# Aggregation rows gathered in place, statistics one job earlier, one more bias laid by ScalarE

## What was changed

The target's x rows of the aggregation are gathered straight into `orow`, where the result takes their place, and are no longer held in the ring `gs`: 22 blocks are gathered among the message steps, more at their end, the rest within the aggregation. The ring of gathered messages grows from 4 to 7 steps. In edge steps no statistics are taken in the last job: a message step takes two pairs in job 3, an aggregation step two in job 0; the side tasks of message steps move from job 3 to the last. The first aggregation pair of each step is seeded by ScalarE from `bias_agg`, so that its matmul with the ones goes. Of the 20 groups of five sort lanes VectorE makes two and GpSimd the others (five and 15 before), and the tile types are counted over partitions, with one more small transpose.

```diff
-ASLOTS, ATILES = 4, 4
+ASLOTS, ATILES = 7, 4
...
+AHEAD0, AHEAD = 7, 2
...
+SEEDED_EDGES = (0,)
...
-GTILES = 34
-AGG_X = (18, 22, 26, 0)
-AGG_M = (4, 8, 12, 30)
+GTILES = MSLOTS * MTILES
+AGG_M = (0, 4, 8, 12, 16, 20, 24)
...
-                        seeds, is_dense and pair in SEEDED[st.kind])
+                        seeds, pair in SEEDED[st.kind] if is_dense else st.kind == AGG and pair in SEEDED_EDGES)
...
+        bias_agg = sb("bias_agg", [P, 2, F])
...
+        lanes = pre("lanes", [P, RING, P])
+        tiles1 = pre("tiles1", [P, RING, TILES])
+        under_sort = taken[0]
...
-        orow = sb("orow", [P, pl.FULL, F])
+        orow = sb("orow", [P, BLOCKS, F])
+        ROW = 4 * F
+        START = cdiv(taken[0], 2 * ROW) * 2
+        assert START < BLOCKS and BLOCKS % 2 == 0
+        free_after_sort = BLOCKS - START + under_sort // ROW
+
+        def place(b):
+
+            return (b + START) % BLOCKS
...
-            return c % 4 == 3
+            return c % 8 == 7
...
         def edge_x(st, q):
-            return gs[:, st.gx + 2 * q:st.gx + 2 * q + 2, :]
-
-        def stores_in(slots):
-
-            return [(u, 16 * sum(1 for i in range(MSTEPS) if i % MSLOTS == u)) for u in slots]
+            if st.kind == MSG:
+                return gs[:, st.gx + 2 * q:st.gx + 2 * q + 2, :]
+            b = place(st.nth * ATILES + 2 * q)
+            return orow[:, b:b + 2, :]
...
             def gather_x(st):
-                into = g_in if st.kind == MSG else a_in
-                first = 0 if st.kind == MSG else TILES
-                for k in range(st.edge_tiles):
-                    c = first + st.nth * st.edge_tiles + k
+                for k in range(MTILES):
+                    c = st.nth * MTILES + k
                     G.indirect_dma_start(
                         out=gs[:, st.gx + k, :], out_offset=None, in_=x[:, :],
-                        in_offset=bass.IndirectOffsetOnAxis(ap=gidx[:, c:c + 1], axis=0)).then_inc(into[st.slot], 16)
+                        in_offset=bass.IndirectOffsetOnAxis(ap=gidx[:, c:c + 1], axis=0)).then_inc(g_in[st.slot], 16)
+
+            def gather_block(b):
+
+                G.indirect_dma_start(
+                    out=orow[:, place(b), :], out_offset=None, in_=x[:, :],
+                    in_offset=bass.IndirectOffsetOnAxis(ap=gidx[:, TILES + b:TILES + b + 1], axis=0)
+                ).then_inc(a_in[b // ATILES], 16)
 
             def gather_m(st):
                 for k in range(ATILES):
@@ -434,26 +466,33 @@
                 st = pl.step(s)
                 wait(pool, m_out[st.slot], 16 * st.turn)
                 gather_x(st)
-
-
-            pool.wait_ge(s_turned, 3)
-            for t, under in enumerate(((3,), (4,), (), (0,))):
-                for u, count in stores_in(under):
-                    pool.wait_ge(m_out[u], count)
-                pool.sem_inc(fetches, 1)
-                gather_x(pl.step(AGG0 + t))
-            for u, count in stores_in((1, 2)):
-                pool.wait_ge(m_out[u], count)
+                if st.nth == AHEAD0 - 1:
+                    pool.wait_ge(s_turned, 3)
+                    pool.sem_inc(fetches, 1)
+                if st.nth >= AHEAD0:
+                    for b in range(AHEAD * (st.nth - AHEAD0), AHEAD * (st.nth + 1 - AHEAD0)):
+                        gather_block(b)
+            for b in range(AHEAD * (MSTEPS - AHEAD0), free_after_sort):
+                gather_block(b)
+            fetched = free_after_sort
+            for u in range(MSLOTS):
+                pool.wait_ge(m_out[u], 16 * sum(1 for i in range(MSTEPS) if i % MSLOTS == u))
             pool.sem_inc(fetches, 1)
             for t in range(ASLOTS):
                 gather_m(pl.step(AGG0 + t))
-            for s in range(AGG0, ROOT0 - ASLOTS):
-                pool.wait_ge(fin_e, last_edge(pl.step(s)))
-                pool.sem_inc(fetches, 1)
-                gather_x(pl.step(s + ASLOTS))
-                gather_m(pl.step(s + ASLOTS))
-
             pool.wait_ge(s_need, 1)
+            pool.wait_ge(s_weights, 1)
+            pool.wait_ge(fin_e, last_edge(pl.step(BRIDGE0 - 1)))
+            pool.sem_inc(fetches, 1)
+            for s in range(AGG0, ROOT0):
+                if s >= AGG0 + 1 and s - 1 + ASLOTS < ROOT0:
+                    pool.wait_ge(fin_e, last_edge(pl.step(s - 1)))
+                    pool.sem_inc(fetches, 1)
+                    gather_m(pl.step(s - 1 + ASLOTS))
+                for b in range(fetched, min(fetched + ATILES, BLOCKS)):
+                    gather_block(b)
+                fetched = min(fetched + ATILES, BLOCKS)
+
             for b in range(pl.FULL):
...
-                A.activation(psO[j.n % PSLOTS][:, :, :], bias_two[:, :, :], ACT.Copy).then_inc(seeds, 1)
+                A.activation(psO[j.n % PSLOTS][:, :, :], (bias_agg if j.agg else bias_two)[:, :, :], ACT.Copy).then_inc(seeds, 1)
...
-                        landed = g_in[st.slot] if st.kind == MSG else a_in[st.slot]
-                        dve.wait_ge(landed, 16 * st.edge_tiles * (st.turn + 1))
+                        if st.kind == MSG:
+                            dve.wait_ge(g_in[st.slot], 16 * MTILES * (st.turn + 1))
+                        else:
+                            dve.wait_ge(a_in[st.nth], 16 * ATILES)
...
             def types_of_tiles():
-                qb = iota_f[0:1, 0:TILES].rearrange("a (r q) -> a r q", r=1).broadcast_to([1, R - 1, TILES])
-                eb = total[0:1, 3, 0:R - 1].rearrange("a (r q) -> a r q", q=1).broadcast_to([1, R - 1, TILES])
-                link(V.tensor_tensor(begun[:, :, :], qb, eb, ALU.is_ge))
-                link(V.tensor_reduce(tile_type[:, :], begun[:, :, :].rearrange("a r q -> a q r"), AX_X, ALU.add))
+                dve.wait_ge(s_line, 1)
+                link(V.tensor_copy(line_f[:, :], line_i[:, :]))
+                link(V.tensor_scalar(begun[:, :], total[:, 3, 0:R - 1], line_f[:, 0:1], None, ALU.is_le))
+                to_pe(V.tensor_reduce(tile_col[:, :], begun[:, :], AX_X, ALU.add))
 
             def pack_types():
+                from_pe()
+                link(V.tensor_copy(tile_type[:, :], psP[0:1, 0:TILES]))
...
-                    n = min(2, pl.FULL - j.tile)
-                    V.scalar_tensor_tensor(out=orow[:, j.tile:j.tile + n, :], in0=psO[v][:, 0:n, :], scalar=0.0,
-                                           in1=edge_x(st, j.pair)[:, 0:n, :], op0=ALU.max, op1=ALU.add).then_inc(fin_e, 1)
+                    rows2 = edge_x(st, j.pair)
+                    V.scalar_tensor_tensor(out=rows2, in0=psO[v][:, :, :], scalar=0.0, in1=rows2,
+                                           op0=ALU.max, op1=ALU.add).then_inc(fin_e, 1)
+
+            def clear_lane():
+                dve.wait_ge(s_btwo, 64)
+                V.memset(bias_agg[0:1, :, :], 0.0).then_inc(s_lane0, 1)
...
-                    pieces = list(all_pairs(far))
+                    pieces = iter(all_pairs(far))
                     for i, j in enumerate(st.jobs):
+                        last = i == len(st.jobs) - 1
                         split(pl.job(j.n + 1))
                         if i == 1 and after_edges:
                             scales(nxt)
                         if j.dense or st.kind == MSG:
                             finish(j)
-                        if i < len(pieces):
-                            bn(far, pieces[i:i + 1] if i < len(st.jobs) - 1 else pieces[i:])
+                        if not last:
+                            many = 2 if i == (0 if st.kind == AGG else 3) else 1
+                            bn(far, [q for _, q in zip(range(many), pieces)])
                         if j.dense and st.kind == AGG:
                             finish(pl.job(j.n - 1))
                         if i == 2 and nxt.kind == AGG:
                             select(nxt)
-                        if i == 3 and st.kind == MSG and st.nth in msg_tasks:
+                        if last and st.kind == MSG and st.nth in msg_tasks:
                             msg_tasks[st.nth]()
...
+            def turn_types():
+                from_dve()
+                nc.tensor.transpose(psP[0:1, 0:TILES], tile_col[0:TILES, :], ident[0:TILES, 0:TILES]).then_inc(s_pp, 1)
```

More of the change, by code:

```diff
@@ L1 @@
+import math
 from contextlib import ExitStack
@@ L75, in __init__ @@
         self.slot, self.turn = self.nth % ring, self.nth // ring
-        self.gx = MTILES * self.slot if self.kind == MSG else AGG_X[self.slot]
+        self.gx = MTILES * self.slot
         self.gm = AGG_M[self.slot % ASLOTS]
@@ L139, in build @@
         early = ExitStack()
+        taken = [0]
         def pre(name, shape, dt=F32):
+            taken[0] += cdiv(math.prod(shape[1:]) * (2 if dt == BF16 else 4), 64) * 64
             return early.enter_context(nc.sbuf_tensor(name, shape, dt))
@@ L185, in build @@
         hT_b = [sb(f"hT_b{v}", [P, 2 * KC, P], F32R) for v in range(2)]
-        w_sb = pre("w_sb", [P, KC * R * F])
+        lanes = pre("lanes", [P, RING, P])
```

(32 more changed lines are left out.)

## The program it belongs to

```python
h = relu(layernorm(x))                       # x is 50000 x 256, fp32
seg = dst * 8 + edge_type                    # 12500 edges, sorted by dst, 8 types
sums = segment_sum(h[src], seg, 50000 * 8)
cnt = segment_sum(ones, seg, 50000 * 8)
mean = (sums / max(cnt, 1)).reshape(50000, 8, 256)
out = einsum('nri,rio->no', mean, W) + h @ W_root + bias
return x + relu(out)
```

## Where the time went without the edit

| | before |
|---|---|
| median of three runs | 746.66 us |
| profiled execution | 746.92 us, span 745.1 us, mean granted clock 0.983 |
| PE (TensorE matmul) busy | 687.2 us, 92% |
| PEld (weight load) busy | 643.4 us, 86% |
| DVE (VectorE) busy | 644.4 us, 86% |
| ACT (ScalarE) busy | 585.9 us, 79% |
| POOL (GpSimd) busy | 444.2 us, 60% |
| chain that ended last | PE 44%, DVE 33%, ACT 13%, issue 7%, DMA 1% |

### One profiled run, no edit

One profiled execution on the slowest core, in us unless ns is written; L12 is line 12 of the kernel. 1 busy time (PEld: TensorE's weight loads), 2 busy tenths in 40 slices (PEclk: granted clock), 3 DMA queues, 4 the chain that ended last, 5 costly groups with the idle time before them and its releaser, 6 DMA issues.

```text
span 745.1 us, 15868 instructions
## 1 busy us (share of the span) xinstructions
PE 687.2 (92%) x5020; PEld 643.4 (86%) x5020; DVE 644.4 (86%) x1393; ACT 585.9 (79%) x1257; POOL 444.2 (60%) x503
## 2 busy tenths in 40 slices
PE   4899998999899899998999999999999999999990
PEld 3699997899888788998899999999898999999990
DVE  6999999688888888769888888988888889999980
ACT  4566678788778678889888888888887889999980
POOL 1197437465555554446477777777777777666521
PEclk9999999999999999999999999999999999999995
DMA  6954468777776767878677777777777679999841
GB/s 214 317 183 145 167 233 301 251 227 253 237 232 209 235 196 202 269 249 304 215 240 226 230 241 229 232 243 226 226 243 233 228 241 348 345 353 347 322 164 57
DMA packets 68614, 179.11 MB, mean 240 GB/s; under 512 B 10461, under 2 KB 27256, under 8 KB 68534
## 3 DMA queue, kind: packets, MB, share of 16 engines
q1 hardware_dynamic: 48582, 125.53, 48.5%
q0 software_dynamic: 19536, 51.79, 23.1%
q10 hardware_dynamic: 416, 0.79, 0.3%
HBM read 101.08 MB, written 78.56 MB: 241 GB/s over the span
## 4 chain that ended last, share of the span: by engine, by line
PE 44%; DVE 33%; ACT 13%; issue 7%; DMA 1%; SPq 0%; POOL 0%; ACTq 0%; POOLq 0%; DVEq 0%
PE psO L986 22%; PE psO L970 11%; PE psT L947 9%; DVE raw L572 9%; DVE hT_b L801 6%; DVE xr L809 5%; ACT h L491 5%; ACT hT_a L499 4%; DVE tiles L663 4%; DVE smat L793 3%; ACT gs L510 3%; PE psO L975 1%; PE psO L999 1%; DVE nmean L582 1%; DVE lanes L662 1%
## 5 line engine op out<-in xcount | busy, mean ns | idle before, releaser
L421 POOL DMA_INDIRECT gs<-in_x_dram,gidx x208 | 203.6, 979 | 152.0 <-issue 68.1
L491 ACT ACTIVATE h<-xr,nmean,rstd 128x256 f32<-128x256 f32 x392 | 212.2, 590 | 35.7 <-DVE nmean L582 35.5
L947 PE MATMUL psT<-ident,h 128*128 128x128 f32 x1200 | 182.5, 275 | 11.3 <-ACT h L491 10.9
L986 PE MATMUL psO<-wr_a,hT_a 128*128 128x256 f32 x912 | 173.1, 312 | 9.7 <-ACT hT_a L499 9.7
L801 DVE TENSOR_TENSOR hT_b<-psT,hT_a 128x512 fp32r<-128x512 f32 x228 | 156.1, 685 | 27.5 <-ACT hT_a L499 27.0
L947 PEld LDWEIGHTS psT<-ident,h 128*128 128x128 f32 x1200 | 145.7, 142 | 28.3 <-issue 10.4
L986 PE MATMUL psO<-wr_a,hT_b 128*128 128x256 f32 x912 | 147.8, 284 | 8.8 <-DVE hT_b L801 8.8
L809 DVE SCALAR_TENSOR_TENSOR xr<-psO,xr 128x512 f32<-128x512 f32 x196 | 134.1, 684 | 14.3 <-PE psO L986 13.7
L986 PE MATMUL psO<-wr_b,hT_a 128*128 128x256 f32 x912 | 146.1, 283 | 0.0
L986 PEld LDWEIGHTS psO<-wr_a,hT_a 128*128 128x128 f32 x912 | 129.6, 190 | 15.2 <-ACT hT_a L499 11.8
L499 ACT ACTIVATE hT_a<-psT 128x512 fp32r<-128x512 f32 x228 | 131.7, 578 | 5.7 <-PE psT L947 5.2
(11 more groups left out here) (162 smaller groups left out, 598.9 us busy)
## 6 DMA issues: line engine op xcount, KB each, us to landing
out_dram<-xr SPq DMA_DIRECT2D x98, 512.0 KB, 3.3
xr<-in_x_dram SPq DMA_DIRECT2D x97, 512.0 KB, 5.7
msgs<-gs SPq DMA_DIRECT2D x18, 768.0 KB, 4.5
smat<-dsts SPq DMA_DIRECT2D x25, 256.0 KB, 4.7
gs<-in_x_dram,gidx POOLq DMA_INDIRECT x208, 4.2
w_sb<-in_L_gnn_W_dram SPq DMA_DIRECT2D x2, 1024.0 KB, 11.5
gs<-msgs,midx POOLq DMA_INDIRECT x100, 4.4
out_dram<-orow,oidx POOLq DMA_INDIRECT x99
```

The lines of the kernel that those rows point to most:

```text
L421: G.indirect_dma_start(out=gs[:, st.gx + k, :], out_offset=None, in_=x[:, :], in_offset=bass.IndirectOffsetOnAxis(ap=gidx[:, c:c + 1], axi ...
L491: ins = A.activation(h[j.n % 2][:, c, :], rows1, ACT.Relu, scale=rstd[u][:, t:t + 1], bias=nmean[u][:, t:t + 1])
L947: ins = nc.tensor.transpose(psT[j.n % 2][:, t * KC + k, :], h[j.n % 2][:, t, k * P:(k + 1) * P], ident[:, :])
L986: ins = MM(psO[v][:, t, :], left[u][:, t * KC + k, :], right[:, k, :], start=False, stop=(not j.agg and i == len(terms) - 1 and t == 1 and ...
```

## On the chip

The kernel now needs 1.7% less time.

The changed kernel takes 734.52 us (median of four, 733.98 to 735.32) against 746.61 us for the kernel before on the same chip; the ratio is 0.9834, 95% interval 0.9815 to 0.9853. The forecast was 726 us with a range of 714 to 739 us: the direction and the range hold, the size is 12.1 us instead of 20.6.

The account below looks back on a forecast made before the run. The prediction took TensorE to bound the message and aggregation steps. From 746.7 us it subtracted 11 (aggregation), 8 (message steps) and 2 (lanes and types), giving about 726 us, 8 in 10 between 714 and 739 us.

Parts of the forecast that it names:

- Message steps: forecast 8 us: In the 18 message steps, early statistics were to free 8 us, at most about TensorE's idle 9.7 us.
- Sort and link: allowed 2 us: Fewer sort lanes on VectorE and a shorter count of tile types: 2 us, an allowance without a measured row.
- Aggregation: forecast 11 us: In 25 aggregation steps, early statistics and one bias matmul less: some 14 us, taken as 11 because VectorE is nearly full.
- between 9.6 us, TensorE's work, and 10.2 us as before: Aggregation step: four TensorE jobs of 2.30 us and one bias of up to 0.38 us, 9.6 against 10.2 us.
- The wait of 1.10 us for the square root: In an aggregation step, the square root's wait for the last statistics should go once the last job takes none.
- at most 9.5 us: Aggregation: 25 bias matmuls of 379 ns taken from TensorE, less because they overlap the next load; ScalarE gets 14.4 us of copies.
- The way to the other side: Early gathers delay message gathers, or aggregation steps wait 0.3 us more, near 753 us; chance of over 0.3% slower 0.07.
- 52 early gathers: GpSimd's gathers moved earlier, into the message steps, might delay the message gathers; GpSimd is busy half of the time there.

## Review

### Why the prediction was right about the direction and wrong about the size

**Main cause.** The kernel became 12.1 us faster (734.52 from 746.61 us) chiefly because in the message steps VectorE no longer runs its side tasks ahead of the last statistics of a step. The kernel before with this reordering alone takes 739.06 us against 745.29 us in the same set of runs, ratio 0.9918 (0.9895 to 0.9941), and its message steps take 190.3 us from first to last typed product, as in the whole change, against 199.9 us before. With the old order put back into the changed kernel they take 197.0 us, so 6.7 of these 9.6 us are the order; the other 2.9 us go with two stretches of lower granted clock that the profile of before has there and the profiles of these three kernels don't. Another 3.2 us come from sort and link and 1.9 us from the aggregation; 2.6 us are lost at the start and in the dense steps at the end.

**Message steps: forecast 8 us, measured 9.6, for a reason only half seen.** The forecast took TensorE's idle time there, 9.7 us, as the most that early statistics could free, and expected 8 us of it. That the sum came this close is in part luck, since the order brought 6.7 us and the clock the rest. Late statistics alone cost nothing: in light steps, those without a long side task of VectorE (a part of the preparation of the aggregation that is done beside the message steps), ScalarE waited 0.97 to 1.04 us for them before, 0 after, and the step took 10.2 us both times, because TensorE had work queued (busy all 30 us from 146 to 176 us). The cost arose where a side task of VectorE stood before the last statistics; there the square root waited 2.3 to 3.2 us, TensorE ran dry (busy 10.51 of 12 us from 188 to 200 us), and steps took 11.5 to 12.7 us. Thirteen steps with and near such tasks took 147.8 us before (square root to square root, 145.35 to 293.15) and take 139.8 us after; 1.7 of these 8.0 us are one of the two stretches of lower clock. Both halves of the reordering count, the statistics a job earlier and the task a job later: with the statistics put back into the last job, but the task kept behind them, the stage takes 196.8 us, of which some 1.7 us are such a stretch in its first step.

**Sort and link: allowed 2 us, measured 3.2** (95.6 to 92.4 us, and 92.3 to 92.5 us in every kernel that has this part). Of these, 1.5 us lie between the first and the last product of the sort lanes (62.6 to 61.1 us) and 1.7 us behind it. Part of the latter may be clock: between 99 and 118 us the mean granted clock was 0.91 before and 1.00 after. Which of the two edits, lanes or tile types, brings how much wasn't tried.

**Aggregation: forecast 11 us, measured 1.9. This is the step that failed.** The forecast put the new step between 9.6 us, TensorE's work, and 10.2 us as before, and gave ScalarE and VectorE no more than a slowing by their load, about 223 and 222 us of the stage. It started from TensorE as the engine that bounds these steps, because it was busy 246.75 of 254 us, and turned a wait of ScalarE straight into time of TensorE. That premise was wrong already before the change: from 440 to 470 us the chain held no piece of TensorE, but ran round a ring of VectorE and ScalarE. The loads came out as forecast (220 and 221 us of 252), but loads don't set a step when engines wait for each other in a ring: from ScalarE's normalisation over the carried sum, VectorE's result and scales, back to the next normalisation. The wait of 1.10 us for the square root went, as predicted; its time stayed in the ring. First, the two statistics that were moved into the first job stand in VectorE's queue ahead of the scales, which start 3.3 us after the square root is done: ScalarE's wait for the mean, 0.71 us a step before, grew to 0.94 us. Second, ScalarE's new bias copy needs the PSUM buffer that VectorE's result frees, and waits in order, with all later work of ScalarE behind it: 0.28 us of wait and a copy of 0.60 us. So ScalarE's waits of 1.10 and 0.71 us, 1.81 us in a step, became 0.94, 0.28 and 0.60 us, together 1.82. A step went from 10.13 to 10.06 us, and its chain held no TensorE after the change either. With the bias given back to TensorE and nothing else changed, the kernel takes 724.62 us and the chain is TensorE alone, 9.60 us a step; with the scales put ahead of the two statistics and the bias left with ScalarE it takes 727.01 us; with both 724.49 us. So without the copy the change is worth 11.7 us in the aggregation (249.5 to 237.8 us), as much as was forecast with it; the copy that was to save TensorE at most 9.5 us costs 9.8 (247.6 against 237.8 us). With the scales first it costs 2.6 us (240.4 against 237.8 us): in neither order does it gain.

**The way to the other side.** The forecast feared that 52 early gathers would delay those of the messages, or that ScalarE and VectorE would make TensorE wait 0.3 us more in each aggregation step (7.5 us in 25 steps, thus 754 us and not 753 with nothing won). The first didn't happen: GpSimd's waits for message stores fell from 59.4 to 14.1 us, and the stage is the same 190.3 us with and without the early gathers. The second did, not as a loss against the time before but as about 9 of the 11 us that were forecast for the aggregation and not won. Gathering x in place moved no time in the message steps; in the aggregation it wasn't tried alone.

### What to carry to other kernels

Where engines work in a ring, price a change by walking the ring of one step, instruction by instruction in each engine's order, and not by busy sums: an engine at 87% of a stage can set it, and one at 97%, as TensorE was here, need not. Look first at whether the engine you want to relieve stands in the chain of the stage. Before moving a matmul of a bounding engine to another one, look at what the copy waits for and what stands behind it in that engine's order. A wait that repeats in each step costs nothing while the step keeps its length, so compare steps with and without the suspected cost first: here light and heavy steps of the same trace told it before any run.

### What the runs showed of the hardware that was not expected

TensorE's granted clock fell twice in the message steps before, and each time the matmuls after it took longer. Windows of the kernel before (start:end, length, busy of PE, PEld, DVE, ACT and POOL, PEclk, DMA share, GB/s), and TensorE's timeline there:

```profile
270.00:272.40 2.40, 1.18 (x10) 1.19 (x11) 1.54 (x3) 2.03 (x5) 0.00 (x0) 1.00 0.89 309
272.40:274.00 1.60, 1.60 (x10) 1.57 (x9) 1.57 (x6) 1.60 (x4) 0.00 (x0) 0.58 0.94 328
274.00:276.70 2.70, 2.70 (x10) 2.12 (x9) 1.33 (x3) 1.59 (x4) 1.89 (x2) 0.61 0.33 111
276.70:279.00 2.30, 2.30 (x23) 2.30 (x21) 1.49 (x3) 1.58 (x3) 1.80 (x2) 1.00 0.38 102
```

```profile
267.07 1.89 PE L970 MATMUL psO<-w_sb,hT 128*128 x8
...
271.22 0.73 PE L986 MATMUL psO<-wr_a,hT_a 128*128 128x256 f32 x4 [1.81 <-ACT hT_a L499]
...
273.63 3.10 PE L970 MATMUL psO<-w_sb,hT 128*128 x8
```

After an idle time of 1.81 us the clock is 0.58 and 0.61 of full speed for about four microseconds, mostly at the lower of its two levels, 1.2 and 2.4 GHz, and eight typed products take 3.10 instead of 1.89 us. The step that holds this dip took 12.03 us; in the changed kernel with VectorE's old message order put back, which has the same wait but a granted clock of 1.00 through that step, it took 10.36 us. So the idle time alone doesn't decide it, and what does stays open. The first message step, with a clock of 0.70 from 131.0 to 135.4 us after an idle time of 1.82 us, took 15.17 us against 13.51 in that same kernel, 1.66 us more, so that two dips account for about 3 us of the 199.9. A kernel may or may not pay them: of seven runs of the kernel before on one chip, four with a mean clock of 0.988 took 743.87 to 745.29 us, and one with 0.983 took 747.22 us. The mean clock alone doesn't give the time, though: on another chip four runs of this kernel, all with 0.987, took 746.67 to 749.58 us. The kernel with the bias given back to TensorE and the scales moved ahead had such a dip (0.57 from 130 to 134 us) at its first message step, and took 192.0 us for these steps where those with one of the two edits took 190.4; the kernel with the statistics of the message steps alone put back had one too (0.84 from 123 to 133 us). The Trainium skill, "TensorE: Matmul & The Clock Gate", Part 1, names the same two rates and says that how many matmuls run at the lower one after a kernel's start varies from run to run; these traces show both rates, and such a variation in the middle of the kernel as well.
